# Layer-norm statistics moved to ScalarE, token tiles loaded five units ahead, and a shorter chain for the last row, in a fused attention and mixture-of-experts block

### What is the reference?

```python
mod = (silu(c) @ wmod).reshape(8, 6, 1, 256)
sa, ca, ga, sb, cb, gb = (mod[:, i] for i in range(6))      # ga, gb kept at least 0.25 from zero
h = layernorm(x) * (1 + ca) + sa
q, k, v = split(h @ w_qkv.T, 3)                              # 256 channels each
q, k = rope(heads(rms_norm(q, q_norm_w))), rope(heads(rms_norm(k, k_norm_w)))
mask = (q_idx >= k_idx) & (q_idx - k_idx <= 127)
p = softmax(where(mask, q @ k.T / sqrt(16), -inf))           # 16 heads of 16 channels
x = x + ga * (merge(p @ v) @ w_o.T)
h = layernorm(x) * (1 + cb) + sb
top_s, top_i = top_k(h @ Wg.T, 2); share = softmax(top_s)
y = sum over the two experts e of share_e * ((silu(h @ W1[e].T) * (h @ W2[e].T)) @ W3[e].T)
x = x + gb * y
```

### What does the change do?

- The mean and variance of both layer norms are computed on ScalarE, as two passes with an accumulated sum (`means`, `spreads`), in place of VectorE's `bn_stats`/`bn_aggr`. The first norm's `normalise` goes to ScalarE too. The second norm's modulation stays on VectorE. GpSimd computes the reciprocal roots and the centres.
- Token tiles have six places in place of three, their loads are issued five units ahead in place of two (two for the first of a row), and `route` is done for two tiles at once.
- Tables of units get a third entry for row 7, whose chain from attention to tiles is set to fewer units (its first tile at unit 144 of the whole in place of 154, though not ahead of the tiles before it). For the middle rows the later stages (router, places, scatter, tiles) move some units later. `TILES` becomes 0, 8, 8, 8, 8, 23, 0, 23: rows 0 and 6 give no tiles of their own.
- Row 0's query scores are handed over by head (`maxed` counts heads), not by unit.
- `h2` has two buffers, used by the row's parity.
- `keep_warm` runs two matmuls a unit in place of four before unit 0.

```diff
-TILES = [1] + [FULL] * (SPLIT - 2) + [2 * FULL + E - 2] + [1] + [2 * FULL + E - 2]
+TILES = [0] + [FULL] * (SPLIT - 2) + [2 * FULL + E - 1] + [0] * (B - SPLIT - 1) + [2 * FULL + E - 1]
...
-STATS_AT, LN1_AT = [-29, -28], -22
-NORM_AT = [-25, -25, -24, -24]
+MEAN_AT, SPREAD_AT, RSTD_AT, NORM_AT, LN1_AT = [-31, -30], [-29, -28], -27, [-26, -25], -22
...
-ATTN_AT = [14, 18]
-GA_AT, WO_GA_AT, X_AT, MOD_AT = 6, 12, 10, 8
-WO_AT = [18, 20]
-STATS2_AT, RESID_STORE_AT = [19, 20], 21
-MODULATE_AT = [21, 23, 24, 25]
-LN2_AT = 26
-LOGITS_AT, BEATS_AT, TIES_AT, RANK_AT, SHARE_AT, BROUGHT_AT, RANKS_AT = 28, 28, 29, 31, 32, 33, 32
-PLACES_AT = 35
-EXPERTS_AT = [36, 37, 39, 40]
-SCATTER_AT = [36, 37, 38, 39]
-TILES_AT = 42
+GA_AT, WO_GA_AT, X_AT, MOD_AT = 6, 12, 12, 12
+ATTN_AT = [14, (18, 18, 17)]
+WO_AT = [(18, 18, 17), (20, 20, 18)]
+MEAN2_AT, SPREAD2_AT = [(19, 19, 18), (20, 20, 18)], [(21, 21, 19), (22, 22, 19)]
+RSTD2_AT, RESID_STORE_AT = (23, 23, 20), (21, 21, 19)
+MODULATE_AT = [(23, 23, 20), (24, 24, 20), (26, 26, 21), (27, 27, 21)]
+LN2_AT = [(28, 28, 22), (30, 30, 22)]
+LOGITS_AT, BEATS_AT, TIES_AT, RANK_AT = (32, 32, 23), (32, 32, 23), (34, 34, 23), (35, 35, 23)
+RANKS_AT, SHARE_AT, BROUGHT_AT, PLACES_AT = (36, 36, 24), (36, 36, 24), (38, 38, 24), (39, 39, 24)
+EXPERTS_AT = [(40, 40, 28), (42, 42, 28), (43, 43, 28), (44, 44, 28)]
+SCATTER_AT = [(40 + t, 40 + t, 27) for t in range(T)]
+TILES_AT = [46] * (B - 1) + [32]
...
+LOAD_AT = [max(T_AT[n] - 5, T_AT[max(r for r in FIRST_TILE if r <= n)] - 2) for n in range(N_TILES)]
+PAIRS = [(n, min(n + 2, FIRST_TILE[f + 1])) for f in range(B) for n in range(FIRST_TILE[f], FIRST_TILE[f + 1], 2)]
...
-                for n in tiles_at(s + 2, T_AT):
+                for n in tiles_at(s, LOAD_AT):
                     load_tile(n)
...
+            def means(row, which, n):
...
+                for t in (2 * n, 2 * n + 1):
+                    ins = act.activation(to[:, t, 0:D], source[:, t, :], ACT.Identity, scale=-1.0 / (16 * D),
+                                         accum_out=shift[which][:, t:t + 1])
+                ins.then_inc(meaned[which].sem, 1)
+
+            def spreads(row, which, n):
...
+                for t in (2 * n, 2 * n + 1):
+                    ins = act.activation(to[:, t, 0:D], source[:, t, :], ACT.Square, scale=1.0 / 16,
+                                         bias=shift[which][:, t:t + 1], accum_out=spread[which][:, t:t + 1])
+                ins.then_inc(stats_out[which].sem, 1)
+
+            def normalise(row, n):
...
+                for t in (2 * n, 2 * n + 1):
+                    ins = act.activation(xn[:, t, :], x_early[:, t, :], ACT.Identity, scale=rstd1[:, t:t + 1],
+                                         bias=centre[0][:, t:t + 1])
...
-            def early_stats(row, n):
-                x_early_loaded.wait(dve, row)
-                for t in (2 * n, 2 * n + 1):
-                    ins = dve.bn_stats(stats1[:, t, :], x_early[:, t, :])
-                step(ins)
-                for t in (2 * n, 2 * n + 1):
-                    ins = dve.bn_aggr(moments1[:, t, :], stats1[:, t, :])
...
-            def route(n):
+            def route(q):
+
+                a, z = PAIRS[q]
...
+                step(dve.tensor_tensor(is_first[:, two], brought[:, :, 0], expert[:, a:z], ALU.is_equal))
+                step(dve.tensor_tensor(apart[:, two], brought[:, :, 2], is_first[:, two], ALU.mult))
...
+                dve.tensor_tensor(tile_weight[:, at], apart[:, two], brought[:, :, 1], ALU.add)
+                dve.tensor_tensor(tile_to[:, at], brought[:, :, 3], is_first[:, two], ALU.subtract).then_inc(routed.sem, 1)
...
                     ins = dve.tensor_tensor_reduce(score[a][:, 0:nk], score[a][:, 0:nk], band[:, 2 * P - nk:2 * P], 1.0, -3e38,
                                                    ALU.add, ALU.max, row_max[:, t, n:n + 1])
-                ins.then_inc(maxed.sem, 1)
+                    ins.then_inc(maxed.sem, 1)
...
             def query_scores(row, t, g):
 
                 k_out.wait(pe, row, t)
-                scores.take(pe, maxed, row, G * t + g)
+                number = A * (G * t + g)
+                if row > 0:
+                    scores.take(pe, maxed, row, number + A - 1)
+                else:
+                    scores.held = (maxed, row, number + A - 1)
...
                 for a in range(A):
+                    if row == 0 and number:
+                        maxed.wait(pe, 0, number - A + a)
...
-                if s < TILES_AT:
-                    keep_warm(4)
+                if s < T_AT[0]:
+                    keep_warm(2 if s < 0 else 4)
```

More of the change, by code:

```diff
@@ L48 @@
 N_TILES = FIRST_TILE[B]
+BATCHES = [f for f in range(B) if TILES[f]]
 MOST = max(TILES)
@@ L91 @@
 TURNS = sorted(set(T_AT) | set(G_AT))
+LOAD_AT = [max(T_AT[n] - 5, T_AT[max(r for r in FIRST_TILE if r <= n)] - 2) for n in range(N_TILES)]
+PAIRS = [(n, min(n + 2, FIRST_TILE[f + 1])) for f in range(B) for n in range(FIRST_TILE[f], FIRST_TILE[f + 1], 2)]
+PAIR = [q for q, (a, z) in enumerate(PAIRS) for n in range(a, z)]
+SLOT = [2 * (q % PAIR_SLOTS) + n - PAIRS[q][0] for n, q in enumerate(PAIR)]
+LOAD_NUMBER = [SLOT[:n].count(at) for n, at in enumerate(SLOT)]
 LATE_AT = [Y_AT[FIRST_TILE[SPLIT] - 1] + 2 + 3 * f for f in range(SPLIT)] + [Y_AT[-1] + 1] * (B - SPLIT)
@@ L97, in rows @@
 def rows(s, at):
[L99 to L103, removed]
+    middle, first, last = (at, at, at) if isinstance(at, int) else (at + (at[0],))[0:3]
+    assert first >= middle - UNITS and middle <= UNITS + last
+    return [row for row in range(B) if s == UNITS * row + (first if row == 0 else last if row == B - 1 else middle)]
 def keys_at(s):
@@ L223, in build @@
         xn = sb("xn", [P, T, D])
-        stats1 = sb("stats1", [P, T, 6])
-        moments1 = sb("moments1", [P, T, 2])
+        shift = [sb(f"shift{n}", [P, T]) for n in range(2)]
+        spread = [sb(f"spread{n}", [P, T]) for n in range(2)]
+        centre = [sb(f"centre{n}", [P, T]) for n in range(2)]
         rstd1 = sb("rstd1", [P, T])
@@ L252, in build @@
         mod2 = sb("mod2", [P, 2, D])
[L253 to L254 removed]
         rstd2 = sb("rstd2", [P, T])
[L256 removed]
+        h2 = [sb(f"h2{n}", [P, T, WIDE]) for n in range(2)]
         h2_t = sb("h2_t", [P, KD, S])
@@ L270, in build @@
         numbered = sb("numbered", [P, T, E])
[L271 to L274, removed]
+        tile_weight = sb("tile_weight", [P, 2 * PAIR_SLOTS])
+        is_first = sb("is_first", [P, 2])
+        apart = sb("apart", [P, 2])
+        no_token = sb("no_token", [P, 2])
+        behind = sb("behind", [P, N_TILES - FIRST_TILE[SPLIT - 1]])
+        tile_to = sb("tile_to", [P, 2 * PAIR_SLOTS], I32)
         ranks = sb("ranks", [P, (T + 1) * E])
@@ L359, in build @@
         cs_r_out = event("cs_r_out", T)
-        stats_out = [event(f"stats_out{n}", 1) for n in range(2)]
+        meaned = [event(f"meaned{n}", 2) for n in range(2)]
+        stats_out = [event(f"stats_out{n}", 2) for n in range(2)]
         rstd_out = [event(f"rstd_out{n}", 1) for n in range(2)]
@@ L400, in build @@
         filled = event("filled", E, 16)
-        tile_loaded = [event(f"tile_loaded{n}", 1, 16) for n in range(SLOTS)]
+        tile_loaded = [event(f"tile_loaded{n}", 1, 16) for n in range(2 * PAIR_SLOTS)]
         turned = event("turned", 1)
@@ L490, in load_tile @@
                         scattered[t].wait(sp, f)
-                    experts_out.wait(sp, f)
+                    experts_out.wait(sp, BATCHES.index(f))
                     if f == SPLIT - 1:
@@ L494, in load_tile @@
                         sp.wait_ge(cleared, 16 * (E + 1))
-                if n >= SLOTS:
-                    turned.wait(sp, TURNS.index(T_AT[n - SLOTS]))
-                    routed.wait(sp, n - SLOTS)
+                if LOAD_NUMBER[n]:
+                    before = max(m for m in range(n) if SLOT[m] == SLOT[n])
+                    turned.wait(sp, TURNS.index(T_AT[before]))
+                    routed.wait(sp, PAIR[before])
                 place = sp.value_load(at_sb[0:1, n:n + 1], min_val=0, max_val=PLACES - P)
-                sp.dma_start(h_tile[:, n % SLOTS, :], h_sorted[bass.ds(place, P), :])\
-                    .then_inc(tile_loaded[n % SLOTS].sem, 16)
+                sp.dma_start(h_tile[:, SLOT[n], :], h_sorted[bass.ds(place, P), :])\
+                    .then_inc(tile_loaded[SLOT[n]].sem, 16)
             for s in range(FIRST, LAST + 1):
-                for row in rows(s, STATS_AT[0] - 6):
+                for row in rows(s, MEAN_AT[0] - 7):
                     if row > 0:
@@ L627, in times_sin, with early_rstd, late_rstd @@
                 ins.then_inc(sin_done.sem, 1)
-            def layer_rstd(row, which, moments, rstd):
-                stats_out[which].wait(pool, row)
-                step(pool.tensor_scalar(variance[:, :], moments[:, :, 1], LN_EPS, None, ALU.add))
+            def early_rstd(row):
+                stats_out[0].wait(pool, row, 1)
```

(117 more changed lines are left out.)

81 lines of the change are left out of this document (36 added, 45 removed).

### What did one profiled run look like?

One profiled execution on the slowest core, in us unless ns is written; L12 is line 12 of the kernel. 1 busy time (PEld: TensorE's weight loads), 2 busy tenths in 40 slices (PEclk: granted clock), 3 DMA queues, 4 the chain that ended last, 5 costly groups with the idle time before them and its releaser, 6 DMA issues.

```text
span 1108.0 us, 18826 instructions
## 1 busy us (share of the span) xinstructions
PE 852.2 (77%) x5856; PEld 517.5 (47%) x5856; DVE 574.6 (52%) x2349; ACT 358.3 (32%) x713; POOL 423.0 (38%) x694
## 2 busy tenths in 40 slices
PE   8677888878878767887888788887876578926683
PEld 7455455545545333544454445444443345614451
DVE  3264453654655465457545755466445147535544
ACT  1211333333324322343344333443333233402231
POOL 4311443433353345334524453356327425331221
PEclk9899999999979796899789968898898699957886
DMA  5400067100011010201120111011202214366554
GB/s 147 157 1 20 7 184 241 64 30 21 31 39 51 4 39 30 73 21 59 35 74 24 58 35 54 25 54 43 55 28 90 82 39 130 101 196 186 202 156 147
DMA packets 51041, 84.00 MB, mean 76 GB/s; under 512 B 8626, under 2 KB 33842, under 8 KB 50946
## 3 DMA queue, kind: packets, MB, share of 16 engines
q1 hardware_dynamic: 43746, 62.99, 18.8%
q0 software_dynamic: 7200, 19.82, 4.9%
HBM read 42.84 MB, written 39.68 MB: 74 GB/s over the span
## 4 chain that ended last, share of the span: by engine, by line
PE 45%; DVE 15%; issue 14%; POOL 12%; ACT 7%; DMA 5%; SPq 1%; POOLq 0%; ACTq 0%; DVEq 0%
PE ps_m L1246 7%; PE ps_s L1284 6%; DVE ps_s L897 5%; PE ps_s L1267 4%; PE ps_h L1389 4%; PE ps_o L1295 3%; POOL h_sorted L645 3%; PE ps_h L1210 3%; PE ps_m L1255 3%; PE ps_x L1407 3%; POOL probs L597 2%; ACT probs L742 2%; POOL outputs L659 2%; PE ps_m L1323 2%; PE ps_s L1389 2%
## 5 line engine op out<-in xcount | busy, mean ns | idle before, releaser
L897 DVE CUSTOM_DVE_ANT_0 ps_s<-ps_s,band 128x256 f32<-128x256 f32 (+1 forms) x512 | 184.7, 422 | 105.8 <-PE ps_s L1267 104.0
L597 POOL TENSOR_SCALAR_AFFINE_SELECT probs<-probs 128x512 f32<-128x512 f32 x128 | 82.0, 641 | 401.9 <-ACT probs L742 401.8
L742 ACT ACTIVATE probs<-ps_s 128x1024 f32<-128x1024 f32 (+1 forms) x128 | 117.5, 918 | 127.2 <-PE ps_s L1284 126.4
L1284 PE MATMUL ps_s<-q_t,k_t 32*128 32x256 f32 (+1 forms) x1024 | 96.7, 451 | 62.8 <-DVE row_max L897 62.4
L659 POOL DMA_INDIRECT outputs<-y_tile,tile_to x78 | 77.5, 994 | 154.5 <-ACT y_tile L789 131.0
L1267 PE MATMUL ps_s<-k_t,q_t 32*128 32x256 f32 (+1 forms) x1024 | 91.9, 430 | 24.3 <-ACT k_t L730 11.7
L1295 PE MATMUL ps_o<-probs,v_pad 128*32 128x256 f32 (+1 forms) x1024 | 80.5, 388 | 38.2 <-POOL probs L600 30.8
L1246 PE MATMUL ps_m<-wqkv,h_t 128*128 128x256 f32 (+1 forms) x256 | 105.4, 537 | 5.7 <-ACT v_pad L725 1.7
L1284 PEld LDWEIGHTS ps_s<-q_t,k_t 32*128 32x128 f32 x1024 | 45.0, 205 | 98.9 <-DVE row_max L897 72.5
L870 DVE TENSOR_TENSOR weighted<-ps_m,norm_w 128x512 f32<-128x512 f32 x32 | 22.1, 692 | 129.8 <-ACT square L719 129.8
L1210 PE MATMUL ps_h<-ident 128*128 128x128 f32 x632 | 87.9, 289 | 1.7 <-POOLq L565 1.7
(11 more groups left out here) (189 smaller groups left out, 1364.8 us busy)
## 6 DMA issues: line engine op xcount, KB each, us to landing
h_tile<-h_sorted SPq DMA_DIRECT2D x78, 130.0 KB, 2.2
h_sorted<-empty SPq DMA_DIRECT2D x8, 1040.0 KB, 10.5
x_early<-in_x SPq DMA_DIRECT2D x8, 512.0 KB, 3.8
x_sb<-in_x SPq DMA_DIRECT2D x8, 512.0 KB, 4.3
resids<-x_sb SPq DMA_DIRECT2D x8, 512.0 KB
q_t<-outputs SPq DMA_DIRECT2D x8, 512.0 KB, 6.4
k_t<-outputs SPq DMA_DIRECT2D x8, 512.0 KB, 7.1
h_sorted<-empty SPq DMA_DIRECT2D x1, 2860.0 KB, 11.6
```

Of the source, the lines that this page charges most:

```text
L597: pool.affine_select(out=seen[:, :, 0:P], in_=seen[:, :, 0:P], compare_op=ALU.is_ge, fill=0.0, base=0, pattern=[[0, A], [1, P]], channel_m ...
L742: act.activation(probs[:, (UNITS * row + unit) % PROBS, :, 0:nq], ps_s[:, :].rearrange("p (a c) -> p a c", a=A)[:, :, 0:nq], ACT.Exp).then ...
L897: ins = dve.tensor_tensor_reduce(score[a][:, 0:nk], score[a][:, 0:nk], band[:, 2 * P - nk:2 * P], 1.0, -3e38, ALU.add, ALU.max, row_max[:, ...
L1284: pe.matmul(score[a][:, 0:nq], k_t[row % 2][at, g, j * P:(j + 1) * P], q_t[row % 2][at, g, j * P:j * P + nq], start=True, stop=True).then_ ...
```

### How fast was the old version?

| | |
|---|---|
| median of 3 runs | 1111.7 us (1105.34 to 1114.38) |
| the profiled execution | 1109.79 us, span 1108.0 us, mean granted clock 0.884 |
| TensorE matmul busy | 852.2 us, 77% of the span |
| TensorE weight load busy | 517.5 us, 47% |
| VectorE busy | 574.6 us, 52% |
| GpSimd busy | 423.0 us, 38% |
| ScalarE busy | 358.3 us, 32% |
| chain that ended last, by engine | PE 45%, DVE 15%, issue 14%, POOL 12%, ACT 7%, DMA 5% |

### What was expected?

Three stages had separate limits: TensorE and VectorE alternating at the start, TensorE's wait for VectorE's maxima in the rows, combining and loads alternating at the end. 1111.7 - 12 - 20 - 8 = about 1072 us, range 1042 to 1106.

### Did it help?

New time over old: 0.968, so faster.

The changed kernel takes 1079.6 us in the median of five runs (1075.6 to 1095.6), the kernel before 1113.0 us (1105.3 to 1118.0). The ratio is 0.968, 95% interval 0.964 to 0.972: faster by 33 us, where 40 had been forecast.

The account below looks back on a forecast made before the run.

Parts of the forecast that it names:

- 12 us at the start: Ahead of the first keys: 10 us from handing row 0's score banks over by head, 2 us from half the warming matmuls.
- 20 in the rows: Steady rows: of TensorE's wait for VectorE's maxima, counted as 52 us over seven rows, 20 us are won.
- 8 at the end: VectorE's combining and SyncE's loads take turns; gapless row 7 tiles and unheld token tiles give 8 us despite row 5's later tiles.
- VectorE loses eight statistics, so the maxima come sooner; 20 us are won after what ScalarE gives back: Steady rows: VectorE sheds an estimated 8 us a row, shortening TensorE's wait for maxima; 20 us won net of ScalarE's extra work.
- the largest wait: Steady rows: TensorE's wait for VectorE's maxima, 44.9 us in 600, counted as 52 us over seven rows.
- ScalarE's price: Each row: 16 accumulator passes at 380 + 199 ns and four normalisations, some 11 us a row ahead of the next unit's evictions.
- the rival forecast of 1146 us: Rows: ScalarE's extra 11 us fall on the chain in six tenths of 77 us, VectorE's relief wins nothing; slower: 0.07.
- Row 0's scores handed over by head: Start: hides TensorE's 0.72 us of a 2.48 us unit in some 14 units, 10 us.
- The warming matmuls: Start: halving them was guessed to win 2 us more.

### Why the total was right and its parts were not

**The total.** The forecast was 1072 us within 1042 to 1106; measured were 1079.6 us, against 1113.0 before. Its sum was 12 us at the start, 20 in the rows and 8 at the end. The traces give about 5, 27 to 30, and none. That the sum came out is in good part luck: what won the rows has no term in it, and the end's 8 us did not come.

**The main cause is where the middle rows' later stages stand, not where the statistics run.** Those stages (the second norm's modulation and transposes, router, places, scatter) were moved later and further apart, which the second buffer of `h2` allows. With these units put back to those of before and all else of the change kept, the kernel took 1098.1 us against 1079.6, and the stretch from the first to the last exponential 792.8 us in place of 763.0 (790.5 before the change); its end was 10 us shorter. With the new units alone, put on the kernel before, it took 1095.3 us against 1114.3, and that stretch 772.3 us; its end was 7 us longer. So the units are worth 18 to 19 us from either side, more than half of the gain. About 6 us of the first figure may be the price of the putting back itself: both passes of the second norm then share a unit, and TensorE's wait for ScalarE's `max_rows` grew from 5.9 to 12.1 us. The other 14 to 15 us of the gain were not taken apart, but for the 4.5 us of the start.

**The step that failed: "VectorE loses eight statistics, so the maxima come sooner; 20 us are won after what ScalarE gives back".** VectorE's busy time did fall, from 574.6 to 521.4 us, 6.7 us a row where 8 were forecast (3.9 of it by the statistics and the first normalisation), and TensorE's wait for the maxima fell from 53.2 to 37.1 us between 200 and 890 us. But with the statistics back on VectorE, in the same units, the kernel took 1082.9 us, ratio 0.972 (0.964 to 0.980) against 0.968 (0.964 to 0.972), and the rows were not longer. The wait for the maxima rose by 5 us only. In the old units the relief did shorten that wait (35.0 us), and longer waits for ScalarE's `max_rows` (3.9 to 12.1 us) and GpSimd's masks (23.4 to 38.1 us) took its place. The forecast read the largest wait as a price; it was one of three that stand in for each other.

**ScalarE's price was read too high.** The forecast added the duration of a pass and that of the read of its accumulator, 380 + 199 ns, and came to 11 us a row. ScalarE's busy time says 8.9 us a row (428.9 us against 357.6 with the statistics back on VectorE). The chain of waits of the kernel before shows why: two such passes with both reads took 0.85 us, not 1.16.

```profile
31.41 0.85 ACT square L719 x4
```

No loss from this work can be told in the time, contrary to the rival forecast of 1146 us, by which it would fall on the chain. With both passes of the second norm in one unit it did hold TensorE up: the wait for `max_rows`, which stands behind them in ScalarE's program, was 12.1 us in place of 5.9. The Trainium skill, PSUM — Partial Sum Buffer, section "Engine vs sequencer instructions", says that ScalarE's and VectorE's queues are strict FIFO. The trace agrees with it in that place.

**What the forecast left out.** It took the new table of units for the middle rows as a rearrangement without a price and named no term for it. What can be read of its inside: in the kernel before, the transposes behind the second norm stood in the same unit as those behind a coming row's first norm (unit 10 of a row, counted from 0) and shared the tile `ps_m` with them, so they waited for ScalarE's eviction of the first norm's, 11.6 us between 200 and 890 us. Moved to units 12 and 14 they don't; a wait of the maxima's transposes for the second norm's eviction is new, 4.7 us with the units alone and 3.9 with the whole change. The wait for VectorE's maxima fell too, from 53.2 to 43.2 us with the units alone, and GpSimd's masks took 8 us back (23.4 to 31.8). In all, between the first and the last exponential TensorE stood idle for 146.0 us in place of 160.8 with the units alone, and was busy for 626.3 us in place of 629.7. That the gain came from clearing VectorE in the units with a projection was tested and is wrong: with four pieces of work put back there these units grew from 23.0 to 25.8 us a row, but the row as a whole did not (98.1 us against 99.2), and the time stayed at 1077.5 us. Which of the moved stages carries the rest was not separated. Three token tiles fewer fall before the last exponential than before the change (34 in place of 37; 35 with the units alone); the kernel with the old units has 34 too and is as slow there as before, so they are not the cause.

**The start: the mechanism was right, its size was off.** Row 0's scores handed over by head were to hide TensorE's 0.72 us of a 2.48 us unit, 10 us in all. In the chain of waits of the changed kernel with tiles asked two units ahead, at full clock:

```profile
69.02 1.16 PE ps_s L1322 x8
...
72.70 1.16 PE ps_s L1322 x8
...
76.41 1.15 PE ps_s L1322 x8
```

Two units take 3.7 us, so one 1.85 us: 0.6 us won a unit, not 0.72, and only in the units that have no projection in them. The first exponential came 4.5 us sooner (102.5 against 107.0), the gain of about seven such units, where 14 had been counted. The warming matmuls, guessed at 2 us, were worth nothing: 102.2 us with four of them, 102.5 with two. In the chain of waits of the changed kernel with four of them,

```profile
66.57 1.17 PE ps_s L1322 x8
...
70.70 1.17 PE ps_s L1322 x8
```

two units take 4.1 us, so two matmuls less do win 0.2 us a unit here. But the score unit just ahead of this stretch began at 63.2 us with four and at 66.1 us with two: the first 60 us ran at a granted clock of 1.00 with four and of 0.89 with two.

**The end: no gain, where 8 us were forecast.** Row 7's tiles were to come without a gap, and token tiles no longer to be held behind a combine. The loads and sums of the early rows still take turns. DMA issues of the changed kernel at the end (start, us to issue):

```profile
1001.07 0.92 SPq L549 DMA_DIRECT2D k_t<-outputs  x2
1015.28 0.88 SPq L549 DMA_DIRECT2D q_t<-outputs  x2
1029.82 0.88 SPq L549 DMA_DIRECT2D k_t<-outputs  x2
1043.90 0.88 SPq L549 DMA_DIRECT2D q_t<-outputs  x2
```

That is 14.3 us from row to row; 14.4 were forecast from the kernel before. TensorE's wait for token tiles is gone, but a wait of the same place without a named releaser stands there. From the last exponential on, kernel before:

```profile
PE ps_x L1365 <- DMA h_tile<-h_sorted: 39.7, 7, 15.3
```

and the changed kernel:

```profile
PE ps_x L1420 <- issue: 22.4, 6, 6.6
```

The first load for a combine now comes 102 us after the last exponential (983.3 - 881.3) in place of 78 us (975.4 - 897.5), as by the table of units row 5's tiles begin four units later and are one more; from there to the last loads it takes 96 us in place of 118. The two cancel: the forecast had named row 5's later tiles, but they cost all that it counted as won. Asking for tiles two units ahead in place of five made no difference that can be told (1073.8 us, ratio 0.964, 0.956 to 0.973).

### What carries over to other kernels?

In a pipeline of several engines in program order, the largest wait isn't the price of the engine that it names: here relief of that engine turned into waits for two others, and the gain came from moving dependent stages to other places in the period. Treat a table of positions as a term of the sum of its own, and look for two uses of one buffer in the same slot first; they are the part that a trace prices plainly (11.6 us of a transpose waiting for the eviction of another norm's out of the same tile). Don't add the durations of rows that overlap: busy time, or the distance from start to start, is the price (0.85 us for two passes, not 1.16). If a change has several parts, try the cheap one alone on the old kernel, and take it away from the new one.

### What was not expected of the hardware?

With half the warming matmuls TensorE had less of its clock at the start. Stretches of the changed kernel (PEclk, third from the end, is the mean granted clock as a share of full speed):

```profile
0.00:60.00 60.00, 47.87 (x238) 34.74 (x239) 13.49 (x37) 15.25 (x44) 23.85 (x187) 0.82 0.44 140
60.00:110.00 50.00, 44.94 (x218) 29.90 (x216) 24.97 (x118) 12.43 (x38) 7.60 (x14) 0.60 0.03 12
```

of the same with tiles asked for two units ahead:

```profile
0.00:60.00 60.00, 46.97 (x252) 34.04 (x252) 14.08 (x39) 16.08 (x48) 24.37 (x189) 0.89 0.44 140
60.00:110.00 50.00, 42.73 (x277) 29.15 (x278) 28.64 (x143) 15.79 (x42) 9.56 (x17) 0.90 0.05 12
```

and of the changed kernel with four warming matmuls:

```profile
0.00:60.00 60.00, 46.58 (x302) 36.31 (x304) 16.87 (x49) 17.70 (x53) 26.93 (x192) 1.00 0.43 141
60.00:110.00 50.00, 44.66 (x324) 32.16 (x320) 25.89 (x131) 14.61 (x40) 7.23 (x13) 0.90 0.04 12
```

In the first 60 us all five profiled kernels with two warming matmuls were granted 0.82 to 0.89, that is 1.2 GHz for 14 to 22 us of them; the three with four were granted 0.94 to 1.00, 1.2 GHz for at most 7 us. Two of the five also ran most of the second stretch at 1.2 GHz (0.60 and 0.62) and reached the first exponential at 118.3 and 113.6 us; the other three were granted 0.90 there and reached it at 102.5 us. The Trainium skill, TensorE: Matmul & The Clock Gate, part 1, says that a clock gate in front of the array goes by how busy it has been. That one and the same count of warming matmuls gave both outcomes in the second stretch is what the runs add. Whether it is chance or follows the kernel was not tried; each was profiled once, and the changed kernel's other four executions, without a trace, were shorter by 14 us or more.
